# A graph attention kernel: the other rounds of the fill placed between the halves of the next scores

**Profiler page.** How to read it: one execution, slowest core, us unless ns; L and a number is a source line. 1 busy time by engine, 2 the same in 40 slices (tenths; PEclk the granted TensorE clock), 3 DMA queues, 4 the chain that set the end, 5 groups by cost and what they waited for, 6 DMA issues and landing times.

```text
span 508.7 us, 9571 instructions
## 1 busy us (share of the span) xinstructions
PE 453.5 (89%) x3355; PEld 407.5 (80%) x3397; DVE 380.3 (75%) x1066; ACT 319.6 (63%) x494; POOL 301.4 (59%) x254
## 2 busy tenths in 40 slices
PE   1797798689999999999999999999999999969673
PEld 0586687579888889898998889988988899969572
DVE  5354354569669996898969987899689975898892
ACT  3346464656578665886588656866688656756532
POOL 4255254437667686657767667758665864654350
PEclk9999899979999999999999999999999999998798
DMA  8657287456545773456634776547664372101011
GB/s 242 156 128 183 63 208 145 116 85 152 132 118 124 131 191 75 124 125 156 177 91 106 157 166 114 122 120 195 95 125 126 104 144 23 23 11 32 0 43 46
DMA packets 94644, 59.46 MB, mean 117 GB/s; under 512 B 69888, under 2 KB 86400, under 8 KB 94592
## 3 DMA queue, kind: packets, MB, share of 16 engines
q1 hardware_dynamic: 94592, 58.80, 50.3%
HBM read 37.82 MB, written 4.19 MB: 83 GB/s over the span
## 4 chain that ended last, share of the span: by engine, by line
PE 41%; issue 27%; DVE 16%; POOL 9%; ACT 4%; DMA 2%; SPq 0%; DVEq 0%; POOLq 0%
PE ps_agg L991 12%; PE ps_turn L940 8%; PE ps_mask L980 5%; PE ps_mix L980 5%; POOL hw_scaled L416 4%; DVE n L683 3%; PE ps_score L964 2%; PE ps_score L962 2%; PE ps_score L963 2%; POOL rstd L396 2%; DVE x L672 2%; PE ps_score L967 2%; DVE ah_lo L612 2%; PE ps_turn L1009 2%; DMA x_sb<-in_x_dram 2%
## 5 line engine op out<-in xcount | busy, mean ns | idle before, releaser
L391 POOL TENSOR_SCALAR no_edge<-adj_in 128x1024 bf16<-128x1024 int32 x64 | 75.5, 1180 | 131.9 <-ACT z L475 130.7
L991 PE MATMUL ps_agg<-hw_scaled,n 128*128 128x128 f32 x1024 | 129.5, 282 | 14.9 <-POOL hw_scaled L416 10.8
L991 PEld LDWEIGHTS ps_agg<-hw_scaled,n 128*128 128x128 f32 x1024 | 123.3, 197 | 17.2 <-issue 12.1
L662 DVE CUSTOM_DVE_ANT_0 z<-ps_score,z 128x1024 f32<-128x1024 f32 x57 | 69.5, 1219 | 71.5 <-issue 70.8
L416 POOL TENSOR_SCALAR hw_scaled<-hw,rinv 128x128 f32<-128x128 f32 x64 | 96.6, 1509 | 23.2 <-DVE rinv L703 22.1
L487 ACT ACTIVATE n<-n,low 128x1024 f32<-128x1024 f32 x64 | 73.6, 1150 | 47.9 <-DVE low L694 47.0
L475 ACT ACTIVATE z<-ps_score 128x1024 f32<-128x1024 f32 x57 | 58.5, 1026 | 57.2 <-PE ps_score L967 57.2
L694 DVE CUSTOM_DVE_ANT_0 n<-mask_t,n 128x1024 f32<-128x1024 bf16 x64 | 94.0, 1469 | 0.0
L406 POOL TENSOR_SCALAR z<-z,top 128x1024 f32<-128x1024 f32 x64 | 75.3, 1177 | 19.3 <-DVE top L662 18.2
L683 DVE SCALAR_TENSOR_TENSOR n<-s,s,s_fifth 128x1024 f32<-128x1024 f32 x64 | 85.1, 1330 | 1.2 <-issue 1.2
L481 ACT ACTIVATE prob_t<-ps_turn 128x1024 f32<-128x1024 f32 x64 | 65.3, 1020 | 23.9 <-PE ps_turn L940 23.9
(11 more groups left out here) (93 smaller groups left out, 523.3 us busy)
## 6 DMA issues: line engine op xcount, KB each, us to landing
adj_in<-in_adj_dram SPq DMA_DIRECT2D x64, 512.0 KB, 3.8
out_dram<-elu_sum SPq DMA_DIRECT2D x16, 256.0 KB, 3.4
x_sb<-in_x_dram SPq DMA_DIRECT2D x7, 512.0 KB, 5.1
mask_t<-no_edge SPq DMA_TRANSPOSE x64, 4.4
x_sb<-in_x_dram SPq DMA_DIRECT2D x2, 256.0 KB, 3.0
a_rel<-in_L_gnn_a_dram SPq DMA_DIRECT2D x4, 0.5 KB, 4.2
w_wide<-in_L_gnn_W_dram SPq DMA_DIRECT2D x1, 64.0 KB, 5.4
a_pair<-in_L_gnn_a_dram SPq DMA_DIRECT2D x2, 0.5 KB, 5.0
```

Of the source, the lines that this page charges most:

```text
L391: pool.tensor_scalar(no_edge[m % EDGE_RING][:, :], adj_in[m % ADJ_RING][:, :], -1.0, FAR, ALU.add, ALU.mult).then_inc(mask_ready, 1)
L662: nc.vector.tensor_tensor_reduce(out=z[m % Z_RING][:, :], in0=scores_bank(m)[:, :], in1=z[m % Z_RING][:, :], scale=1.0, scalar=-3e38, op0= ...
L991: ins = nc.tensor.matmul(ps_agg[:, c * P:(c + 1) * P], n1[v % N1_RING][:, c * P:(c + 1) * P], hw_scaled[v % 4][:, :], start=(u == 0 and c ...
```

**Timings so far.**

- median of 3 runs: 512.23 us (510.84 to 513.15)
- the profiled execution's own time: 510.55 us
- its span: 508.7 us
- TensorE (PE) busy: 453.5 us, 89%
- VectorE (DVE) busy: 380.3 us, 75%
- ScalarE (ACT) busy: 319.6 us, 63%
- GpSimd (POOL) busy: 301.4 us, 59%

**Task.**

```python
h = jnp.maximum(_layernorm(x, axis=-1), 0.0)
x = x + _L0_gnn_ref(h, adj, L0_gnn_a_0, L0_gnn_a_1, L0_gnn_a_2, L0_gnn_a_3)
h = jnp.maximum(_layernorm(x, axis=-1), 0.0)
x = x + _L1_gnn_ref(h, adj, L1_gnn_W, L1_gnn_a)
return x

# layer 0: e_k = leaky_relu(einsum('bid,bjd->bij', h * a_k[:, 0], h), 0.2)
scores = jnp.where(adj == 1, e_0, NEG_INF)      # adj == 2, 3, 4 take e_1, e_2, e_3
...
alpha = jax.nn.softmax(scores, axis=-1)
return jnp.einsum('bij,bjd->bid', alpha, h)

# layer 1
h = jnp.einsum('bnf,fo->bno', x, W)
e = jax.nn.leaky_relu(s1[:, :, None] + s2[:, None, :], negative_slope=ALPHA)   # s1 = h @ a1, s2 = h @ a2
att = jax.nn.softmax(jnp.where(adj > 0, e, jnp.float32(NEG_BIG)), axis=1)
return jax.nn.elu(jnp.einsum('bij,bjo->bio', att, h))
```

**Change tried.** In the slots of the fill, TensorE issues the other round after the first 512 columns of the next scores, where it stood after both halves and their mask; ScalarE takes it right after the exponential, ahead of relu0, and VectorE at the head of the same slot, where it stood at the head of the next. The fill, in which the scores run ahead, lasts one slot longer (slot 14 now has the scores of tile 15, slot 15 has none). Statistics, spread, shift and normalisation of graph 1 for layer 0 come one slot earlier. In the fill add_mix stands ahead of top on VectorE.

```diff
--- before.py
+++ after.py
@@ -29,7 +29,7 @@
 AGG_BEHIND = 2
 SLOTS = G + LAG + AGG_BEHIND
 
-FILL = LAG
+FILL = LAG + AGG_BEHIND - 1
 MASK_AHEAD = 2
 ADJ_RING, EDGE_RING, Z_RING, PT_RING, N1_RING = 3, 4, 3, 2, 4
 HW_COLS = D + 2
@@ -49,6 +49,12 @@
 
     b, rest = divmod(n - slot, T)
     return b if rest == 0 and 0 <= b < B else None
+
+
+def before_at(n, slot):
+
+    b = graph_at(n, slot)
+    return 1 if graph_at(n + 1, slot) == 1 else None if b == 1 else b
 
 
 def score_tiles(n):
@@ -425,7 +431,7 @@
                     b = graph_at(n, slot)
                     if b is not None:
                         inverse_deviation(1, slice(k * HALF_T, (k + 1) * HALF_T), 2 * b + k + 1)
-                b = graph_at(n, SHIFT0_SLOT)
+                b = before_at(n, SHIFT0_SLOT)
                 if b:
                     inverse_deviation(0, slice(0, T), b + 2)
                 if n + MASK_AHEAD < G:
@@ -508,14 +514,31 @@
                 nc.scalar.activation(s1_fifth[b % 2][:, :], ps_turn[:, :], ACT.Copy,
                                      scale=SLOPE).then_inc(turn_taken, 2)
 
+            def take_round(n):
+
+                for half, slot in enumerate(TURN0_SLOTS):
+                    b = graph_at(n, slot)
+                    if b:
+                        turned_h0(b, half)
+                b = graph_at(n, H1_SLOT)
+                if b is not None:
+                    turned(("h1", b), h1_t[:, :])
+                b = graph_at(n, HW_SLOT)
+                if b is not None:
+                    take_hw(b)
+                b = graph_at(n, S_SLOT)
+                if b is not None:
+                    take_s1(b)
+
             for n in range(SLOTS):
                 v = n - LAG
 
                 if 0 <= v - 1 < G and n <= G:
                     exp1(v - 1)
-                if n <= FILL:
+                if n < FILL:
                     if n >= 1:
                         exp0(n - 1)
+                        take_round(n)
                     for m in score_tiles(n):
                         relu0(m)
                 else:
@@ -533,23 +556,12 @@
                     if b is not None:
                         normalise(x1[b % 3], h1, 1, 2 * b + half + 1, half)
                 for half, slot in enumerate(NORM0_SLOTS):
-                    b = graph_at(n, slot)
+                    b = before_at(n, slot)
                     if b:
                         after(act, mix_done, T * (b - 1))
                         normalise(x_sb[b % 2], h[b % 2], 0, b + 2, half)
-                for half, slot in enumerate(TURN0_SLOTS):
-                    b = graph_at(n, slot)
-                    if b:
-                        turned_h0(b, half)
-                b = graph_at(n, H1_SLOT)
-                if b is not None:
-                    turned(("h1", b), h1_t[:, :])
-                b = graph_at(n, HW_SLOT)
-                if b is not None:
-                    take_hw(b)
-                b = graph_at(n, S_SLOT)
-                if b is not None:
-                    take_s1(b)
+                if n >= FILL:
+                    take_round(n)
                 b = graph_at(n, ELU_SLOT)
                 if b is not None:
                     after(act, y_ready, 2 * b)
@@ -739,8 +751,8 @@
                 v = n - LAG
 
                 for half, slot in enumerate(TURN0_SLOTS):
-                    b = graph_at(n - 1, slot)
-                    if b:
+                    b = graph_at(n if n < FILL else n - 1, slot)
+                    if b and n != FILL:
                         turned_h0(b, half)
                 b = graph_at(n - 1, ELU_SLOT)
                 if b is not None:
@@ -749,6 +761,9 @@
                     leaky1(v)
                 if 0 <= v - 1 < G:
                     invert_total(v - 1)
+
+                if 2 <= n < FILL and n % T != 1:
+                    add_mix(n - 2)
                 for m in score_tiles(n):
                     top(m)
                 if n == 0:
@@ -758,8 +773,7 @@
                     dve.wait_ge(wa_copied, 1)
                     nc.vector.tensor_scalar(wa1_fifth[:, :], ones[:, :], wa[:, 0:1], SLOPE,
                                             ALU.mult, ALU.mult).then_inc(wa_ready, 1)
-
-                if 2 <= n <= G and n % T != 1:
+                if FILL <= n <= G and n % T != 1:
                     add_mix(n - 2)
                 if 0 <= v < G:
                     low(v)
@@ -778,12 +792,12 @@
                     if b is not None:
                         spread(1, k * HALF_T, (k + 1) * HALF_T, T * b + (k + 1) * HALF_T)
                 for k, slot in enumerate(STATS0_SLOTS):
-                    b = graph_at(n, slot)
+                    b = before_at(n, slot)
                     if b:
                         dve.wait_ge(x_loaded[b % 2], 16 * ((b + 1) // 2))
                         for t in range(k * HALF_T, (k + 1) * HALF_T):
                             nc.vector.bn_stats(stats[0][:, t, :], x_sb[b % 2][:, t, :]).then_inc(stats_ready[0], 1)
-                b = graph_at(n, SPREAD0_SLOT)
+                b = before_at(n, SPREAD0_SLOT)
                 if b:
                     spread(0, 0, T, T * (b + 1))
                 if n == CHECK0_SLOT:
@@ -949,10 +963,10 @@
                 turn(("h0a" if half == 0 else "h0b", b), lambda c: h[b % 2][:, c, 0:D],
                      range(half * HALF_T, (half + 1) * HALF_T))
 
-            def scores(m):
+            def scores(m, between=None):
 
                 b, t = divmod(m, T)
-                after(pe, z_ready, m - 1 if m <= FILL + 1 else m)
+                after(pe, z_ready, m - 1 if m <= FILL else m)
                 tile = slice(t * P, (t + 1) * P)
                 hi, lo, a_hi, a_lo = h_hi[b % 2], h_lo[b % 2], ah_hi[b % 2], ah_lo[b % 2]
                 for c in range(0, N, BANK):
@@ -962,6 +976,8 @@
                     nc.tensor.matmul(out_, a_hi[:, tile], hi[:, cols], start=True, stop=False)
                     nc.tensor.matmul(out_, a_hi[:, tile], lo[:, cols], start=False, stop=False)
                     nc.tensor.matmul(out_, a_lo[:, tile], hi[:, cols], start=False, stop=False)
+                    if c == 0 and between is not None:
+                        between()
                 pe.wait_ge(mask_ready, m + 1)
                 for c in range(0, N, BANK):
                     ins = nc.tensor.matmul(scores_bank(m)[:, c:c + BANK], ident_bf[:, :],
@@ -1017,29 +1033,8 @@
                 pe.wait_ge(turn_taken, TAKEN["hw", b])
                 turn(("s1", b), lambda c: hw[b % 2][:, c, D:D + 1].to_broadcast([P, P]))
 
-            pe.wait_ge(consts_ready, 4)
-            for half in range(2):
-                turn_h0(0, half)
-            for n in range(SLOTS):
-                v = n - LAG
-                if n <= FILL:
-                    if n >= 1:
-                        turn_y(n - 1)
-                    for m in score_tiles(n):
-                        scores(m)
-                else:
-                    for m in score_tiles(n):
-                        scores(m)
-                    if n <= G:
-                        turn_y(n - 1)
-                if n == 0:
-                    pe.wait_ge(weights_loaded, 16 * 6)
-                    nc.tensor.transpose(ps_mix[:, 0:P], w_sb[:, :], ident[:, :]).then_inc(w_t_done, 1)
-                    pe.wait_ge(w_t_ready, 1)
-                    nc.tensor.matmul(ps_mix[:, 256:258], w_t[:, :], a_pair[:, :], start=True,
-                                     stop=True).then_inc(wa_done, 1)
-                if 0 <= v - AGG_BEHIND < G:
-                    aggregate(v - AGG_BEHIND)
+            def other_round(n):
+
                 for half, slot in enumerate(TURN0_SLOTS):
                     b = graph_at(n, slot)
                     if b:
@@ -1054,6 +1049,32 @@
                 b = graph_at(n, S_SLOT)
                 if b is not None:
                     turn_s1(b)
+
+            pe.wait_ge(consts_ready, 4)
+            for half in range(2):
+                turn_h0(0, half)
+            for n in range(SLOTS):
+                v = n - LAG
+                if n < FILL:
+                    if n >= 1:
+                        turn_y(n - 1)
+                    for m in score_tiles(n):
+                        scores(m, (lambda: other_round(n)) if m else None)
+                else:
+                    for m in score_tiles(n):
+                        scores(m)
+                    if n <= G:
+                        turn_y(n - 1)
+                if n == 0:
+                    pe.wait_ge(weights_loaded, 16 * 6)
+                    nc.tensor.transpose(ps_mix[:, 0:P], w_sb[:, :], ident[:, :]).then_inc(w_t_done, 1)
+                    pe.wait_ge(w_t_ready, 1)
+                    nc.tensor.matmul(ps_mix[:, 256:258], w_t[:, :], a_pair[:, :], start=True,
+                                     stop=True).then_inc(wa_done, 1)
+                if 0 <= v - AGG_BEHIND < G:
+                    aggregate(v - AGG_BEHIND)
+                if n >= FILL:
+                    other_round(n)
```

**After the run.** Faster: a run takes 1.3% less time than it did.

The kernel after took 505.59 us (median of 4 runs, 504.23 to 506.62) against 511.7 us for the kernel before; the ratio is 0.9871, 95% interval 0.9835 to 0.9907. Run again beside the experiments it took 505.55 us against 512.1 us, ratio 0.9860 (0.9821 to 0.9899). It is about 6.3 us faster, somewhat less than half of the 13.5 us that were forecast, and 505.59 us lies just above the range of 495 to 505. The spans of the profiled executions, 508.7 and 502.8 us, differ by 5.9 us.

The account below looks back on a forecast made before the run. The prediction took TensorE to bound the fill: waits of 9.0, 1.9 and 1.5 us, 4.0 of clock and 1.2 in slot 14 gave 17.6 us saved, less 4.2 of new waits: net about 13.5, 498.7 us, range 495 to 505.

Parts of the forecast that it names:

- what the fill saves reaches the end: Pipeline fill: TensorE sets the pace there and stays busy from 132 us on, so time saved should reach the end.
- the new wait: Fill slots: the round between the score halves waits for the exponential to free ps_turn, 0.6 us in seven slots, 4.2 us.
- The copies: Fill slots: ScalarE's and VectorE's copies of the round are just covered by TensorE's second half, mask and mix, about 3 us.
- 9.0 + 1.9 + 1.5: Fill waits of TensorE expected to go: three for ah_lo 9.0 us, s_fifth 1.9, hw tail for the mix sum 1.5.
- 1.1 of the clock: Part of the 4.0 us clock term, from the 12 us window at clock 0.91, near the idle stretches.
- the window that was priced: The 12 us window from 48 to 60 us, where the clock was 0.91, used for the forecast's clock term.
- TensorE sets the pace wherever the change acts: Fill: a slot without an extra round is TensorE back to back, so its removed waits count as saved time.
- the 1.2 us wait of slot 14: Slot 14, which had no scores: TensorE's wait for the exponential is filled by scores of tile 15, saving 1.2 us.
- the clock, 2.9 of its 4.0 us: Two 12 us windows at clock 0.91 and 0.76: 4.0 us regained; 2.9 is the share from slots 14 and 15.
- The rival named in the prediction: Fill: the round ahead of relu and maximum makes z late, old waits return, about 516 us; chance of slower 0.03.

**Why the prediction was wrong, and where it held.**

**The main cause of the gain is the taking of the shared PSUM tile at once.** Before, TensorE (PE) waited 3.0 us in each of three slots for ah_lo (VectorE's last copy of a half-turn of h) and 1.9 us for s_fifth (ScalarE's last copy of the spread of s1), because ScalarE and VectorE took the round only behind relu, normalisation, maximum and mix sum, and 1.5 us ahead of the tail of the hw products for the mix sum, which stood behind the maximum. After the change these waits are all gone, and ten slots of the fill (from the turn of z of slot 4 to that of slot 14) take 54.5 us instead of 64.7. With TensorE's order put back, so that the round stood behind both halves of the scores, but still taken at once, these slots took 54.4 us and the kernel 505.76 us, ratio 0.9848 to the kernel before, against 505.55 and 505.59 us, 0.9860 and 0.9871, for the whole change, a difference far inside the intervals: the place between the halves adds nothing in sum, as it trades 0.5 to 1.0 us of waiting for the exponential in seven slots against 0.95 us of waiting for ah_lo in four and two waits of 0.3 and 0.45 us. (From the turn of z of slot 14 to that of slot 17 its profile has 25.7 us against 24.2, at a lower clock; the times do not show this difference.)

**Held here: what the fill saves reaches the end.** From the first scores of tile 16 on, the kernel took 394.6 us before and 394.9 after. It is no rule: with ScalarE's two exponentials of slot 15 exchanged, TensorE came to these scores 6.3 us earlier, counted from the first turn of z, and the rest took 397.8 us, above all as a wait of 2.4 us for hw_scaled, an operand of layer 1 that GpSimd scales, came in behind them.

**Right: the new wait.** 0.6 us in each of seven slots was forecast, 4.2 us in all; the trace after has 0.5, 0.5, 0.5, 0.4, 0.5, 1.0 and 0.5, 3.9 us. The copies did fit under TensorE's work: ah_lo ended at 97.43 and the next turn of z started at 97.61 without waiting. Up to slot 14 the terms of the prediction (9.0 + 1.9 + 1.5, 1.1 of the clock, less six waits of 0.6) give 9.9 us; measured were 10.2. The clock gave more than its 1.1 us: before, the slot behind the second wait took 4.3 us from its turn of z to its mix products (57.02 to 61.35) instead of 2.7, as the half rate ran on beyond the window that was priced.

**Wrong: slots 14 and 15.** The step that failed is that TensorE sets the pace wherever the change acts: the prediction put the work of VectorE and ScalarE at nothing in the slots where layer 1 comes in. It took two terms from there: the 1.2 us wait of slot 14 filled by scores, and the clock, 2.9 of its 4.0 us, restored because the idle stretches would go. With another 0.6 us wait taken off, 3.5 us were expected to be saved; 2.9 were lost, and these 6.4 us are nearly the whole miss (13.5 us forecast, 5.9 between the spans; another 1.1 us lie at the start, where the first turn of z came later, 0.9 of them because the clock came back later, as it does in some executions of the same program and not in others). The windows that the prediction used showed the warning: from 96 to 108 us VectorE was already busy for 9.12 of 12 us, against 4.10 from 48 to 60. Layer 1 begins in slot 14, with a leaky relu and a minimum of 1024 columns in each slot, and the change put one more maximum (that of tile 15) ahead of the first minimum, and the half-turn of the same slot where VectorE had taken that of the slot before, while TensorE arrived 9 us earlier. In the trace after TensorE waits 6.0 us for the exponential of tile 14, which sits in ScalarE's queue behind one that waits for VectorE's minimum. The clock did not come back but was granted at 0.72 there, and the mix products behind the wait took 3.55 us instead of 1.95.

What the runs showed of this stall:
- With the two exponentials exchanged in that one slot the kernel took 501.79 us: 3.8 us come back, the wait is 1.2 us and the clock 1.00. From the turn of z of slot 14 to the scores of tile 16 it took 9.7 us, against 13.1 before and 16.0 after: the 3.5 us forecast for this stretch are then there (3.4). The order of ScalarE's queue is the nearer cause.
- 2.4 us returned as a wait of TensorE for hw_scaled, the operand that GpSimd scales for layer 1 behind VectorE's minimum. With one leaky relu moved besides into an idle stretch of VectorE a slot earlier that wait is 0.7 us and the kernel took 499.65 us against 513.37 beside it. VectorE's load in slots 14 to 16 is the cause behind it, GpSimd's queue a part of it: the last 0.8 us of the 2.4, and the 0.7 that are left, are GpSimd's mask ahead of hw_scaled. From the turn of z of slot 14 to that of slot 17 it is 21.3 us before, 24.2 after, 21.4 with the exchange and 19.5 with both; the 17.8 that the forecast comes to here were reached by no run. Putting VectorE's minimum ahead of its maximum in slot 14 instead gave 503.64 us, no gain.
- With the fill one slot shorter again the kernel took 505.86 us, no difference: the stall of 6.0 us is replaced by one of 4.1 for ah_lo, with about half rate after it again. The lengthening of the fill brought nothing in the times; in the profiles slots 14 to 16 took 25.4 us without it and 24.2 with it.

**The rival named in the prediction** was that a later z would bring the old waits back everywhere, at 516 us. In slots 5 to 13 it didn't happen; in slot 15 something like it did, in that z was taken late, but through layer 1's chain (the minimum, then its exponential) and not through z's own.

**Not tested alone:** the earlier normalisation of graph 1 and the mix sum ahead of the maximum. By the code both are needed for the early taking: in slot 6 the half-turn of h stands ahead of the place where its normalisation used to be, and the tail of the hw products waits for a mix sum that would stand behind a maximum, this behind a relu, and this behind the taking of hw. The wait of 1.5 us for the mix sum, gone after, is thus to be put down to the two moves together.

The Trainium skill, in "Perfetto Trace Analysis", section "Optimization Strategy", says that the most-contended engine can change from one regime of a kernel to the next, and advises to look for its gaps within each regime. The traces here agree: PE is busy for 90% of the span after, but in the window from 96 to 108 us VectorE has 97% (11.65 of 12 us) and PE 50%.

**What to carry to other kernels.**

When a change takes waits out of the fill, price it slot by slot with the load of every engine in each slot; where the second stage of the pipeline comes in, another engine may set the pace at once, and an earlier arrival turns into another wait. When a tile of PSUM is shared by several kinds of rounds, take it at the head of the consumers' queues; where the producer stood was then of little weight here (505.76 against 505.6 us). And where an in-order queue holds two independent operations of two stages, put ahead the one whose input is there first: an engine that was half idle (ScalarE, 5.97 of 12 us busy) held up the busiest one for 6 us.

**What the runs showed of the hardware.**

**VectorE and GpSimd hold each other up.** The leaky relu with two inputs in SBUF takes 1.26 to 1.28 us alone, but 1.91 and 2.13 us where a GpSimd operation of 128x1024 was running at its start. In the trace of the kernel after, at 102.27 us, it starts while GpSimd's z (from 101.30, ending 103.34) is running, and ends at 104.40, that is 1.06 us after z, close to its own length; the mask that GpSimd starts at 103.42 ends at 105.31, 0.91 us after the leaky relu, and takes 1.89 instead of 1.05. Five more such leaky relus, one in this trace and four in two of the variants, ended 1.06 or 1.07 us after GpSimd's operation. They run one after the other rather than side by side. Beside GpSimd's small hw_scaled (128x128, from 105.41 to 106.88) the leaky relu at 106.33 took 1.38 us, though, only 0.1 more than alone. With 0.6 and 0.9 us on two leaky relus this adds 1.5 us to VectorE's queue in just the two slots where it is the limit. The Trainium skill, in "SBUF — State Buffer", section "SBUF: two separate sides", has this as a rule: a VectorE operation with two SBUF inputs and a GpSimd operation that reads SBUF share a port pair as "an **exclusive lock**, not a bandwidth split". The durations here agree with that, but for the one beside hw_scaled.

**A wait of TensorE can cost the clock, and its length matters, but not alone.** The mix products behind the 6.0 us idle stretch took 3.55 us, the half rate (1.2 of 2.4 GHz), and in the run that cut the stretch to 1.2 us they took 2.03 and the granted clock of that window was 1.00. The kernel before has two waits of nearly the same length, 8 us apart:

```profile
48.94 1.06 PE L940 MATMUL ps_turn<-ident,z 128*128 128x128 f32 x8 [2.99 <-DVE ah_lo L612]
...
57.02 1.21 PE L940 MATMUL ps_turn<-ident,z 128*128 128x128 f32 x8 [2.95 <-DVE ah_lo L612]
```

Behind the first the products ran at full rate (a product of 512 columns 0.39 us), behind the second at half rate (0.63 us) until about 61 us.

**The clock at the start comes back at different moments in executions of the same program.** The kernel after and its variants have the same instructions up to slot 4, and yet the first turn of z in their profiled executions started at 22.77, 23.13, 23.37, 23.93, 23.94, 24.06 and 24.07 us; in the late ones the scores of tile 1 ran at half rate to their end, in the early ones not (before: 22.85). Up to 0.25 us of it is there already at the first turn of h (12.59 to 12.84); from that turn on it is 10.2 to 11.2 us, and this is the clock. So up to 1.0 us of a difference between two profiled spans is this alone, 0.9 us of it between the kernels before and after. Behind the turn of z of slot 17, where these kernels have the same instructions too, the rest took 386.1 to 387.8 us; what makes that spread stays open.
